# Straight-line streams with carried tails, and local exponentials taken per head pair, in a kernel of group norm, attention and routed experts

## The chip, the core and the metric

One core of one Trainium2 chip runs one program. The metric is the device time of an execution in microseconds (us). TensorE multiplies (its weight loads are listed apart as PEld), VectorE (DVE) and ScalarE (ACT) move results out of PSUM and do the pointwise work, GpSimd (POOL) does some pointwise work and issues indirect DMAs, and SyncE (SP) issues the plain DMAs. Each engine works through its own instructions in order, and waits on semaphores for the others.

## The reference

Input are 4 batches of 256 channels by 1024 positions. Three parts follow each other:

```
x = x + wo(softmax(q k^T / 16) v)            full attention of the group-normed x, per batch, 1024 x 1024
t = t + out([ln(local), ln(glob)])           8 heads of 32: local has a window of +-16 tokens, glob goes over 16 global tokens
t = t + sum of two experts of 8              top two by gate logits, weights by softmax, silu(x W) * (x V) then W2
```

The routing logits come out of the second part's output projection, so the list of the tokens of each expert is only complete when the last batch has gone through the second part.

## The kernel before

The first two parts are done batch by batch (B is 4), the experts after all batches, in 71 tiles of 128 tokens. Every engine runs the same two generators: `full(b)` (first part of batch b, L660 on TensorE, L1115 on ScalarE, L1349 on VectorE) and `mix(b)` (second part and routing, L750, L1170, L1449, and L526 on GpSimd). A generator is cut into steps by `yield`, and `weave` (L125) runs one step of `full(b + 1)` or of `mix(b)` at a time, by the string `WEAVE` (L121). So on each engine the order is written out by hand: 31 steps of full attention of the next batch among 36 steps of local attention of this one. `full(0)` runs alone first. The three woven turns are a hardware loop (`Fori`, L1007, L1252, L1784, L578, and L485 on SyncE). `mix(3)` runs alone after the loop.

Steps of `full`: gm and gv (group norm statistics over the partitions), g0 g1 and v0 v1 (projections), S0 to S7 (1024 scores of a tile of 128 tokens each), T0 to T7 (transposes of the probabilities), O0 to O7 (probabilities times values), X0 X1 (transposes of the normed result).

Steps of `mix`: s1 k0 k1 (scores of the global tokens, keys), q0 q1 (queries), w0 to w3 (windowed values), t1 and ax (global tokens), then 16 blocks of 64 tokens. Block i has L(i) (scores of four head pairs, 96 wide), the softmax, LT(i) (transposes), and every two blocks LP (probabilities times values). After the blocks come a2t, gl and lt1 (the global branch and the norms), U0 to U7 (output projection, whose result VectorE adds up in `combine`, L1624), and routing: `norm_last` (L1637, norm of the token rows), `choose` (L1652, the top two), rk0 and rk1 on TensorE (`ranks`, L940, counts per expert), `enter` (L1670, positions in the lists), each for four tiles at a time. GpSimd then scatters 16 sets of entries to the lists by indirect DMA (L567). Rows normed for the experts go to `xr`, which shares memory with the queries `QM`, and SyncE's `keep` (L475) stores them.

PSUM is four tensors: `full` and `mix` have two each and take them in turn, so an entry of the order must be drained before the entry after next can be written (`freed`, L111).

The softmax of a block (four pairs of 96) before: VectorE adds the band and takes the maximum (L1494, L1498), GpSimd subtracts it (L537), ScalarE takes the exponential of all 384 in one instruction (L1199), VectorE sums (L1503) and inverts (L1504), GpSimd multiplies (L542).

At the end of a batch all 36 steps of `mix(b)` are done before `mix(b + 1)` or `full(b + 2)` issues anything. SyncE loads the next `xin` (L488) only after `keep` of the batch before has landed (L482).

## Time and profile before

| | |
|---|---|
| time, three runs | 1676.01, 1680.82, 1680.77 us; median 1680.77 |
| the profiled execution | 1678.18 us, its span 1676.4 us, mean granted clock 0.923 |
| PE, PEld busy | 1425.9 us (85%), 1206.8 us (72%) |
| DVE, ACT, POOL busy | 835.4 (50%), 438.5 (26%), 583.1 us (35%) |
| full(0) and preparation | 0 to 130 us |
| three woven turns | 130 to 778 us |
| mix(3) alone, expert lists | 778 to 974 us |
| experts | 974 to 1676 us |

The span goes from the first to the last instruction; the execution's time has 1.8 us more around it. Shares are means over stretches with different limits, so the stretches have to be read one by one. A clock of 1.00 is 2.4 GHz for TensorE and 0.50 is 1.2 GHz.

### The profile page before, as it was taken

What the parts mean: (1) busy time and instruction counts of PE and PEld (TensorE: products, weight loads), DVE (VectorE), ACT (ScalarE), POOL (GpSimd) and SP (SyncE); (2) the same over time, 40 slices, a digit from 0 to 9 for tenths busy, and PEclk for the clock granted to TensorE, in tenths of its full rate; (3) what the DMA queues carried; (4) which work ended last, traced back from release to release, by engine and by line L of the source; (5) the groups of instructions that cost most, each with busy time, mean ns of one, the idle gap of its engine ahead of it and who ended that gap; (6) DMA issues with size and microseconds to landing.
All of it is one profiled execution on the core that took longest, in us unless ns stands there. A gap on an engine that the chain in (4) does not pass through costs nothing.

```text
span 1676.4 us, 29744 instructions
## 1 busy us (share of the span) xinstructions
PE 1425.9 (85%) x8556; PEld 1206.8 (72%) x8557; DVE 835.4 (50%) x2342; ACT 438.5 (26%) x774; POOL 583.1 (35%) x397
## 2 busy tenths in 40 slices
PE   5979898579998398996785179999989999999997
PEld 5766788437887177883674168888877888888886
DVE  4544567835677446776378523333333333333333
ACT  1313243122332123331141022222222222222221
POOL 1002131141310412303246365225777775552211
PEclk9979899879899798998897589999999999999999
DMA  6000000040000300002200424111333324121111
GB/s 183 1 26 26 1 2 1 1 102 1 1 1 1 87 16 1 1 1 50 77 1 1 97 62 108 30 26 28 101 94 101 100 33 110 23 32 28 29 17 17
DMA packets 63020, 67.69 MB, mean 40 GB/s; under 512 B 20928, under 2 KB 55232, under 8 KB 62880
## 3 DMA queue, kind: packets, MB, share of 16 engines
q1 hardware_dynamic: 36992, 47.50, 9.7%
q0 software_dynamic: 15680, 18.69, 6.9%
q10 hardware_dynamic: 10224, 0.08, 0.3%
q8 instruction: 50, 0.82, 0.2%
q14 instruction: 74, 0.61, 0.1%
HBM read 48.22 MB, written 18.30 MB: 40 GB/s over the span
## 4 chain that ended last, share of the span: by engine, by line
PE 64%; DVE 13%; issue 6%; DMA 6%; POOL 3%; ACT 2%; POOLq 1%; DVEq 0%; SPq 0%; ACTq 0%
PE ps L657 38%; PE ps L911 3%; PE ps L1063 3%; DMA normed_rows<-shared 3%; PE ps L765 2%; PE ps L774 2%; POOL WS L585 2%; PE ps L729 2%; PE ps L733 1%; PE ps L730 1%; PE ps L815 1%; PE ps L718 1%; DVE shared L1494 1%; PE ps L803 1%; PE ps L1040 1%
## 5 line engine op out<-in xcount | busy, mean ns | idle before, releaser
L657 PE MATMUL ps<-WS,XTh 128*128 x1136 | 390.4, 404 | 9.5 <-POOL WS L589 8.3
L1872 DVE TENSOR_TENSOR HB<-SA,ps 128x512 f32<-128x512 f32 x142 | 97.7, 688 | 397.8 <-ACT SA L1271 397.8
L657 PEld LDWEIGHTS ps<-WS,XTh 128*128 128x128 f32 x1136 | 215.9, 190 | 56.2 <-issue 10.7
L657 PE MATMUL ps<-WS,HTh 128*128 x1136 | 238.2, 294 | 0.3 <-issue 0.3
L657 PE MATMUL ps<-WS,XTl 128*128 x568 | 226.0, 398 | 0.0
L1271 ACT ACTIVATE SA<-ps 128x512 f32<-128x512 f32 x142 | 84.9, 598 | 433.1 <-PE ps L657 433.1
L621 POOL DMA_INDIRECT out_tokens<-YB,YI x71 | 113.3, 1595 | 208.5 <-DVE YB L1882 150.0
L657 PEld LDWEIGHTS ps<-WS,HTh 128*128 128x128 f32 x1136 | 185.3, 190 | 0.5 <-issue 0.5
L537 POOL TENSOR_TENSOR shared<-shared,lmx 128x384 f32<-128x384 f32 x64 | 52.9, 826 | 315.8 <-DVE lmx L1498 315.1
L657 PE MATMUL ps<-WS,HTl 128*128 x568 | 160.2, 282 | 0.0
L567 POOL DMA_INDIRECT expert_lists<-ent,posi x64 | 62.4, 975 | 215.5 <-DVEq L1699 197.5
L657 PEld LDWEIGHTS ps<-WS,XTl 128*128 128x128 f32 x568 | 108.3, 191 | 18.8
L612 POOL DMA_INDIRECT XB<-normed_rows,EN x71 | 69.8, 983 | 131.7 <-issue 46.0
L589 POOL TENSOR_TENSOR WS<-raw,WS 128x2048 f32 (+1 forms) x24 | 110.4, 4599 | 5.8 <-POOL WS L585 5.5
L657 PEld LDWEIGHTS ps<-WS,HTl 128*128 128x128 f32 x568 | 108.4, 191 | 0.0
L585 POOL TENSOR_TENSOR WS<-raw,zeros 128x2048 f32 (+1 forms) x24 | 93.7, 3904 | 15.6 <-SPq L498 10.2
L1876 DVE TENSOR_TENSOR HTl<-ps,HTh 128x512 fp32r<-128x512 f32 x142 | 97.1, 684 | 0.9 <-ACT HTh L1275 0.9
L1063 PE MATMUL ps<-ident,HB 128*128 128x128 f32 x568 | 85.9, 274 | 0.0
L1063 PEld LDWEIGHTS ps<-ident,HB 128*128 128x128 f32 x568 | 71.4, 141 | 19.6 <-issue 0.4
L1275 ACT ACTIVATE HTh<-ps 128x512 fp32r<-128x512 f32 x142 | 84.3, 594 | 1.7 <-PE ps L1063 1.7
L1140 ACT ACTIVATE xin<-ps,sms 128x1024 f32<-128x1024 f32 x32 | 35.7, 1116 | 129.2 <-DVE sms L1409 123.9
L729 PE MATMUL ps<-Vph,PTh 128*128 128x256 f32 x256 | 65.3, 293 | 4.2 <-ACT PTh L1156 2.4
(305 smaller groups left out, 2663.0 us busy)
## 6 DMA issues: line engine op xcount, KB each, us to landing
raw<-in_W SPq DMA_DIRECT2D x16, 1024.0 KB, 8.9
raw<-in_V SPq DMA_DIRECT2D x8, 1024.0 KB, 8.5
xin<-in_x SPq DMA_DIRECT2D x4, 1024.0 KB, 5.7
xb<-in_xtok SPq DMA_DIRECT2D x4, 1024.0 KB, 5.6
out_tokens<-tb SPq DMA_DIRECT2D x4, 1024.0 KB, 8.1
normed_rows<-shared SPq DMA_DIRECT2D x4, 1024.0 KB, 13.5
EN<-expert_lists ACTq DMA_DIRECT2D x71, 1.0 KB, 1.7
XB<-normed_rows,EN POOLq DMA_INDIRECT x71, 2.8
```

The lines of the kernel that those rows point to most:

```text
L567: pool.indirect_dma_start(out=lists, out_offset=bass.IndirectOffsetOnAxis(ap=posi[:, t, s:s + 1], axis=0), in_=ent[:, t, s, :].bitcast(I32 ...
L585: pool.tensor_tensor(to[0], raw[:, k, :], zeros[:, 0:1].to_broadcast([P, WSIZE]), ALU.add).then_inc(hi_ready, 1)
L589: pool.tensor_tensor(to[1], raw[:, k, :], to[0].bitcast(F32), ALU.subtract).then_inc(lo_ready, 1)
L612: pool.indirect_dma_start(out=XB[:, k, :], out_offset=None, in_=xs, in_offset=bass.IndirectOffsetOnAxis(ap=EN[:, k, 0:1], axis=0)).then_in ...
L621: pool.indirect_dma_start(out=out, out_offset=bass.IndirectOffsetOnAxis(ap=YI[:, k, :], axis=0), in_=YB[:, k, :], in_offset=None, compute_ ...
L657: mm = pe.matmul(to, left[l], right[r], start=(k == 0 and n == 0), stop=(k == last and n == 2))
L729: pe.matmul(ps[:, 0:C], PTh[:, t, :], Vph[:, t, :], start=(t == 0), stop=False)
L1063: mm = pe.transpose(bank_h[h][:, t * P:(t + 1) * P], HB[:, h, t * P:(t + 1) * P], ident[:, :])
L1271: act.activation(SA[:, h, :], psums[h][:, 0:512], ACT.Silu).then_inc(silu_done, 1)
L1275: act.activation(HTh[:, u, h], psums[2][:, 512 * h:512 * h + 512].rearrange("p (t n) -> p t n", t=4), ACT.Copy).then_inc(ht_hi, 1)
L1872: dve.tensor_tensor(HB[:, h, :], SA[:, h, :], psums[h][:, 512:1024], ALU.mult).then_inc(hb_done, 1)
L1876: dve.tensor_tensor(HTl[:, u, h], psums[2][:, 512 * h:512 * h + 512].rearrange("p (t n) -> p t n", t=4), HTh[:, u, h].bitcast(F32), ALU.su ...
```

## The change

The four loops over batches become straight code on all engines, run by one string `ORDER` over three streams: f (`full`), m (`mix` without routing) and r (the new `route`). The streams run on from batch to batch, so the tail of one batch can stand behind the head of the next. Semaphore counts and PSUM turns come from a `Plan` made from that string. Routing takes all eight tiles at once in batches 0 to 2 (`ROUTES`), four at a time in batch 3. Written out, the middle of a turn's start is: U6 U7 | norm_last | choose | s1 k0 k1 | gm | gv | q0 q1 | g0 g1 | rk0 (weigh) | enter | w0 w1 | v0 v1 | t1 w2 w3 ax | S0 S1 | L0 L1 sm L2 L3 | T0 | LT0, and its end: T7 | U0 U1 | O7 | U2 U3 | X0 | U4 U5 | X1. (Before, the end was: T7 | U2 U3 | O7 | U4 U5 | X0 | X1 | U6 U7 rk0 | rk1.)

The local softmax: the maximum comes out negated, ScalarE takes the exponential of each head pair with it as bias and lets it accumulate the row sum. GpSimd's subtraction and VectorE's sum fall away. The scales go into the operands beforehand.

```diff
-def mix_jobs(): ...
+def mix_steps(b):
+    extra = {0: ["kv"], 1: ["qk"], 2: ["vm"], 3: ["gg"], 11: ["a2_0"], 12: ["a2_1"], 13: ["lt0"]}
+    steps = [["s1", "k0", "k1"], ["q0", "q1"], ["w0", "w1"], ["t1", "w2", "w3", "ax"], ["L0", "L1", "sm", "L2", "L3"]]
...
+    return steps + [[f"U{t}", f"U{t + 1}"] for t in range(0, NT, 2)] + [[]]
+def route_steps(b):
+    return [step for j in range(ROUTES[b]) for step in ([], [f"rk{j}"], [])]
+ROUTES = [1, 1, 1, 2]
+FIRST = "mfmfmfmmffmmfmffmmmmfmfmfffmfmmmfmmmmfmmfmmfmffmfmfffmmffmffffmfm"
+TURN = "mmrmffmfrrmfmfmfmffmmmmfmfmfmmmmfmfmfmmmfmmfmfmfmfmfmffmffmfmffmffmfmf"
+LAST_TURN = "mmrmrmrmmmmmmmmmmmmmmmmmmmmmmmmmmmmmmmmmmrrrrrr"
+ORDER = "f" * (5 + 3 * NT + 2) + FIRST + TURN + TURN + LAST_TURN
...
-        xr = shared2[:, 0:NT * C].rearrange("p (t c) -> p t c", t=NT)
+        xr = Vw[:, NB - NT:NB, :]
...
-            with sp.Fori(0, B - 1) as b:
-                sp.wait_ge(full_done, FULL.done(b, f"T{NT - 1}"))
-                sp.dma_start(xin[:, :, :], x_v[:, bass.ds(b + 1, 1), :, :].rearrange("p o c n -> p (o c) n")).then_inc(x_loaded, 16)
-                sp.wait_ge(tb_biased, b + 1)
-                sp.dma_start(xb[:, :, :], xt_v[:, bass.ds(b + 1, 1), :, :].rearrange("p o t c -> p (o t) c")).then_inc(xb_loaded, 16)
-                keep(b)
+            load_channels(1)
+            load_tokens(1)
+            for b in range(1, B - 1):
+                load_channels(b + 1)
+                keep(b - 1)
+                load_tokens(b + 1)
+            keep(B - 2)
...
@@ gpsimd, mix
-                pool.wait_ge(rows_kept, b + 1)
-                pool.tensor_tensor(tb[:, :, 0:C], xb[:, :, :], outb[:, :].unsqueeze(1).to_broadcast([P, NT, C]), ALU.add).then_inc(tb_biased, 1)
-                def sub(i):
-                    pool.tensor_tensor(Ls[:, k], Ls[:, k], lmx[:, k].unsqueeze(2).to_broadcast([P, PAIRS, KB]), ALU.subtract).then_inc(lsub_ready, 1)
+                for _ in range(3):
+                    yield
...
+                if b > 0:
+                    pool.wait_ge(rows_stored, b * 32)
+                pool.tensor_tensor(tb[:, :, 0:C], xb[:, :, :], outb[:, :].unsqueeze(1).to_broadcast([P, NT, C]), ALU.add).then_inc(tb_biased, 1)
...
@@ gpsimd, route
+                for j in range(ROUTES[b]):
+                    yield
+                    yield
+                    pool.wait_ge(entries_ready, b + (j + 1))
+                    for t in range(n * j, n * (j + 1)):
+                        for s in range(TOPK):
+                            pool.indirect_dma_start(out=lists, out_offset=bass.IndirectOffsetOnAxis(ap=posi[:, t, s:s + 1], axis=0),
+                                                    in_=ent[:, t, s, :].bitcast(I32), in_offset=None).then_inc(scattered, 16)
+                    yield
...
@@ scalar
                 def local_exp(i):
-                    act.wait_ge(lsub_ready, b * NB + (i + 1))
-                    act.activation(Ls[:, i % 4], Ls[:, i % 4], ACT.Exp, scale=SC1).then_inc(lexp_ready, 1)
+                    k = i % 4
+                    act.wait_ge(lmax_ready, b * NB + (i + 1))
+                    for r in range(PAIRS):
+                        ins = act.activation(Ls[:, k, r, :], Ls[:, k, r, :], ACT.Exp, bias=lmx[:, k, r:r + 1], accum_out=lsm[:, k, r:r + 1])
+                    ins.then_inc(lexp_ready, 1)
...
-                act.wait_ge(rows_kept, b + 1)
...
+                for j in range(ROUTES[b]):
+                    n = NT // ROUTES[b]
+                    act.wait_ge(xs_ready, b + (j + 1))
+                    for t in range(n * j, n * (j + 1)):
+                        act.activation(xr[:, t, :], tb[:, t, 0:C], ACT.Identity, bias=nm[:, t:t + 1], scale=rs[:, t:t + 1]).then_inc(xr_ready, 1)
...
@@ vector
-                    link(dve.tensor_reduce(smx[:, i:i + 1], ps[:, :], AX.X, ALU.max))
-                    dve.tensor_scalar(sms[:, i:i + 1], smx[:, i:i + 1], -SC0, None, ALU.mult).then_inc(smax_ready, 1)
+                    dve.tensor_reduce(sms[:, i:i + 1], ps[:, :], AX.X, ALU.max, negate=True).then_inc(smax_ready, 1)
...
-                    dve.tensor_reduce(lmx[:, k], Ls[:, k], AX.X, ALU.max).then_inc(lmax_ready, 1)
+                    dve.tensor_reduce(lmx[:, k], Ls[:, k], AX.X, ALU.max, negate=True).then_inc(lmax_ready, 1)
...
-                    link(dve.tensor_reduce(lsm[:, k], Ls[:, k], AX.X, ALU.add))
                     dve.reciprocal(lrc[:, k], lsm[:, k]).then_inc(lrec_ready, 1)
...
+                for t in range(0, NT, 2):
+                    combine(t)
+                    combine(t + 1)
+                    yield
+                n = NT // ROUTES[b]
+                for j in range(ROUTES[b]):
+                    norm_last(n * j, n * (j + 1))
+                yield
+            def route(b):
+                for j in range(ROUTES[b]):
+                    choose(j)
+                    yield
+                    weigh(j)
+                    yield
+                    enter(j)
...
+                    yield
```

`weigh` is what stood at the end of `norm_last` and in the middle of `enter`: the logit differences are scaled, and rk0 is drained. On all engines `weave(full(b + 1), mix(b))` inside `Fori` gives way to `for _ in steps: pass` over the one written-out order. VectorE's own writing of four of the eight `xr` tiles (L1648) goes to ScalarE.

## Rows read from the trace of the kernel before

**Rows 1.** Busy time by stretch: length, PE, PEld, DVE, ACT, POOL, PEclk, DMA share, GB/s
```profile
157.15:305.83 148.68, 134.73 (x961) 119.50 (x962) 99.91 (x249) 48.86 (x85) 25.86 (x32) 0.97 0.00 1
305.83:377.76 71.93, 40.93 (x126) 23.97 (x124) 38.73 (x177) 14.41 (x19) 24.76 (x18) 0.76 0.25 60
377.76:531.72 153.96, 140.95 (x961) 125.08 (x962) 99.96 (x248) 48.86 (x85) 25.85 (x32) 0.92 0.00 1
...
752.79:802.45 49.66, 29.70 (x89) 16.72 (x87) 28.82 (x147) 10.16 (x16) 16.86 (x17) 0.86 0.23 43
```

**Rows 2.** Timeline of the first turn from batch to batch: start us, us, engine, line
```profile
308.65 0.16 DVE L1425 RECIPROCAL srec<-ssum 128x1 f32<-128x1 f32 x1
...
313.58 0.48 DVE L1629 SCALAR_TENSOR_TENSOR tb<-ps,rs_mix,tb 128x264 f32<-128x264 f32 x1
...
315.08 0.47 DVE L1629 SCALAR_TENSOR_TENSOR tb<-ps,rs_mix,tb 128x264 f32<-128x264 f32 x1
...
321.17 0.36 DVE L1641 BATCH_NORM_AGGREGATE mv_last<-st_last 128x2 f32<-128x6 f32 x4
...
324.14 0.16 DVE L1645 TENSOR_TENSOR gd<-gd,rs_last 128x4 f32<-128x4 f32 x1
...
328.62 0.37 DVE L1657 MAX8 m<-tb 128x8 f32<-128x8 f32 x4
...
330.77 0.61 PE L945 MATMUL ps<-ohs,tri 128*128 128x32 f32 x2 [10.90 <-DVE ohs L1668]
...
336.35 6.40 PE L765 MATMUL ps<-xnT,QK 128*128 128x512 f32 x8 [4.54 <-issue]
...
342.83 1.23 DVE L1466 TENSOR_REDUCE smx<-ps 128x1 f32<-128x1024 f32 x1
...
357.15 2.47 DVE L1366 BATCH_NORM_STATS2 st_full<-xin 128x6 f32<-128x512 f32 x4 [10.68 <-DMA xin<-in_x]
...
360.10 0.59 PE L673 MATMUL ps<-mv_full,gavg 128*128 128x2 f32 x2 [10.49 <-DVE mv_full L1369]
...
370.06 0.28 PE L677 MATMUL ps<-gvv,gavg 128*128 128x2 f32 x2
...
377.76 0.49 PE L657 MATMUL ps<-hTh,M0h 128*128 128x512 f32 x1 [0.43 <-DVE hTl L1389]
```

**Rows 3.** Timeline of TensorE in the first woven turn: queries and windowed values
```profile
142.50 7.11 PE L765 MATMUL ps<-xnT,lqT 128*128 128x512 f32 x16
...
149.59 7.13 PE L774 MATMUL ps<-lvT,xnT 128*96 128x256 f32 x32
```

**Rows 4.** ScalarE's groups from 130 to 950 us: count, busy us, mean ns, idle before
```profile
L1210 ACT ACTIVATE shared<-ps 96x512 f32<-96x512 f32 x64 | 37.8, 590 | 41.2 <-PE ps L896 40.9
L1199 ACT ACTIVATE shared<-shared 128x384 f32<-128x384 f32 x64 | 33.2, 518 | 55.7 <-POOL shared L537 55.7
L1140 ACT ACTIVATE xin<-ps,sms 128x1024 f32<-128x1024 f32 x24 | 26.8, 1116 | 101.5 <-DVE sms L1409 101.5
...
L1140 ACT ACTIVATION_READ_ACCUMULATOR xin<-ps,sms 128x1 f32 x24 | 4.6, 192 | 0.0
...
L1235 ACT ACTIVATE ge<-gd 128x4 f32<-128x4 f32 x8 | 1.6, 206 | 96.8 <-DVE gd L1645 96.8
```

**Rows 5.** VectorE's groups in the same stretch
```profile
L1503 DVE TENSOR_REDUCE lsm<-shared 128x4 f32<-128x384 f32 x64 | 34.7, 543 | 0.0
```

**Rows 6.** Timeline of mix(3) alone: one round of two blocks, LP to LP
```profile
854.02 2.05 PE L911 MATMUL ps<-shared,Vw 96*128 96x128 f32 x16
...
856.11 0.76 ACT L1219 ACTIVATE loT<-ps 32x256 f32<-32x256 f32 x2 [0.71 <-PE ps L911]
...
859.14 2.05 PE L911 MATMUL ps<-shared,Vw 96*128 96x128 f32 x16
```

**Rows 7.** Chain that ended last, at the end of the lists (start us, us, what)
```profile
934.39 1.00 POOL expert_lists L567
...
953.36 4.69 DMA expert_lists<-ent,posi
```

More of the change, by code:

```diff
@@ L136, in constants, with woven, batches, upto @@
+SLOTS = 2
+LAST = 13
+PLAN = Plan(ORDER)
+def woven(**streams):
+    def batches(stage):
+        for b in range(B):
+            yield from stage(b)
+    left = {s: batches(stage) for s, stage in streams.items()}
+    for s in ORDER:
+        next(left[s])
+        yield s
+def upto(steps, n):
+    for _ in range(n):
+        next(steps)
 def constants():
@@ L1005, in _ @@
             pe.wait_ge(pre_dve, 6)
-            with pe.Fori(0, B - 1) as b:
-                weave(full(b + 1), mix(b))
-            alone(mix(B - 1))
+            for _ in steps:
+                pass
             pe.wait_ge(fields_ready, 1)
```

477 lines of the change are left out of this document (217 added, 260 removed).

## The prediction

> **What bounds the kernel now.** I read the busy times by stretch first. A woven interior, from g0 to the last O, takes 148.7 or 154.0 us with TensorE busy for 134.7 to 141.0 of them: TensorE sets its length. Between two interiors lies a turn of 71.9 us in which TensorE is busy for only 40.9, at a mean clock of 0.76 [rows 1]. The second turn repeats it; the third, into mix(3) alone, takes 49.7 us to its w0 with 29.7 busy. So I read the first turn's timeline. The reader should see three waits of TensorE in it [rows 2]: 10.90 us for VectorE's tail (norm_last, xr, enter, choose) before rk1; then 4.54 us put down to issue, where the engines go back to the head of their loop; then 10.49 us before gm, whose statistics wait for xin. Its load stands in SyncE's queue behind the store of the rows. The experts after 974 us are not touched.
>
> **The turns in the new order.** I count from E, the end of O7 on TensorE (305.8 in the first turn).
>
> VectorE first. From the reciprocal after O7 to the first U drained after the norm are 4.9 us, so it reaches U2 at E+5.2. One U takes 1.5 (313.58 to 315.08) [rows 2]: six of them 9.0, and the copy of X1 about 1.2 (1024 columns from PSUM, as for s1's maximum), so U7 is added up at E+15.4. norm_last took 3.0 for four tiles (321.17 to 324.14); its chain of small operations does not grow with tiles, so eight cost 3.4. choose took 2.1 for four (328.62 to rk1), for eight 3.0. s1's maximum is 1.23 [rows 2]. It is ready at E+23.1.
>
> TensorE meanwhile: U2 to U7 and X0, X1 are done by E+12. s1 takes the PSUM place of U6, free at about E+13.4; half of q's 7.1 is 3.5 for s1 and again for k0 [rows 3], so k0 ends at E+20.5. k1 needs s1's place, hence ScalarE's exponential of s1: 1.1 plus the read of its sum 0.2 [rows 4] after E+23.1, so k1 starts at E+24.4. **This wait of 4 us is what takes the place of the old ones.** After a wait of that kind I charge half a projection at half clock, 1.7, as s1 took 6.40 instead of 3.5 after the old one [rows 2]: k1 ends at E+29.6. Behind it VectorE takes the statistics of xin, by now loaded: xin waits in the new SyncE order for T7 only. That is 2.5, and done at E+28.2, so gm follows k1, gv 1.7 later, q0 q1 end at E+38.5, and from gv to g0 are 7.7 (370.06 to 377.76) [rows 2]: g0 starts at E+39.2.
>
> Old and new hold different work: the old stretch has w0 w1 (7.1) [rows 3], the new one U2 U3 (2.4 by the same timeline's pace, estimated from q's). On equal work the new turn is 39.2 + 7.1 - 2.4 = 43.9 against 71.9: **28.0 us less, twice**. The third turn has no gm: q0 waits for k1's drain (1.2), q ends at E+38.3, less 2.4 is 35.9 against 49.7: **13.8 less**. Both ends of the unknown: no wait before k1 and no slow clock would give 5.7 more in each turn; a VectorE tail 5 us longer than counted takes 5 from each.
>
> **What hides the moved steps.** enter (about 4 us on VectorE) now comes after g0 g1 are drained, near E+48 to 52, while TensorE does w0 w1 and v0 v1 until E+58; t1 needs w0 drained, which VectorE does at E+53.5. Without that cover it would cost up to 4 per turn. GpSimd's scatter moves with it: 16 issues at (953.36-934.39)/15 = 1.26 [rows 7] are 20.2, E+52 to E+73, then the residual add (about 4.5), done at E+77. Behind it in GpSimd's queue stands the first normalization of a block, which LT0 waits for; its row sum comes at about E+82, since ax, S0 S1 and the first L lie before it. So it costs nothing, with 5 us to spare. SyncE's keep is issued after the next xin and before the next xb; its rows are due at E+23, its landing well before window(2), which now waits for it.
>
> **The exponentials.** One of 384 takes 518 ns; four elements take 206, so 0.82 ns an element, 0.28 for 96; a bias as a pointer adds some 0.07 (1024 with bias: 1116 against 206 + 0.82 x 1020 = 1043) [rows 4]. With the read of the accumulator, 192, four pairs cost 4 x 0.54 = 2.2 if nothing overlaps, and 1.2 if the reads vanish behind the next one. I take 1.55: rows issued back to back overlap by about 0.1 at each seam, and there are eight. So ScalarE pays 1.03 more in each of 64 blocks; GpSimd's 0.83 and VectorE's sum, 0.54 [rows 5], go. In the chain of one block this is about equal. In mix(3) alone it is not: a round of two blocks takes 5.12 (854.02 to 859.14) [rows 6], and ScalarE's own work in it becomes 2 x 0.59 + 2 x 1.55 + 0.76 = 5.0 [rows 4, 6], to which some 0.6 for LP's end comes, as its drain cannot start before: 5.7. Five such rounds cost 2.9: **3 more**. In the interiors ScalarE is busy for 49 of 149 us and gets 16.5 more; S, T and O lie between most LT and LP. I charge 1 per interior, and credit 1.8 twice where S0 S1 now cover two VectorE waits before sm and L2: **-0.6 in sum**. The ends are -3 and +5 for each interior.
>
> The Trainium skill (ScalarE: Activation LUTs, What ACT_TABLE_LOAD costs) speaks against splitting: it gives an activation with a pointer bias 280 ns + 0.833 ns an element, back to back 93 ns less. That would make four pairs about 1.16 us without the sum's reads, and the round 5.1: the 3 us above would be none. The trace's separate rows for the accumulator's read are why I do not take it.
>
> **The end of the lists.** In batch 3 the two norm_last and choose(0) come before the first enter. Against the old order enter(0) gains 1.9 (choose(0) no longer between two U) and the xr rows 1.4, and loses a norm_last of 3.0, choose(0) 2.0 and a wait for rk0 of about 1.5. The scatter, on the chain from 934.39 to 953.36 and its landing [rows 7], starts about 2.7 later: **+2.7**. Scales, negated maxima and the semaphores without loops cost nothing: the preparation's multiplications replace copies, and in full(0) TensorE has work meanwhile.
>
> **Sum.** The profiled execution took 1678.2: -56.0 - 13.8 - 0.6 + 3 + 2.7 = -64.7, so 1613.5. The median shown is 2.6 above that execution; I say 1615. About 0.3%, or 5 us, is what a measurement of this kernel can tell from no change.
>
> **Rivals.**
> - *ScalarE becomes the clock (slower).* If every block's extra ScalarE time reaches TensorE, because LT(i+1)'s copy stands behind the exponential of block i+3, the price is 1.03 x 64 = 66: 1615 - 3 - 3 + 66 = 1675, no change. With the upper price of four pairs (2.2) it is 1.7 x 64 = 109: 1718, slower. It decides from 1.1 us exposed per block. For it: LT's copy waits in order, and mix(3) alone has no slack [rows 6]. Against: an interior leaves ScalarE two thirds idle [rows 1]. Chance 0.05, half of it slower, half within the bound.
> - *VectorE's tail is the new wait.* If enter or the drains behind it hold t1 and v, or GpSimd's scatter runs past E+82 and holds LT0, each turn gives back up to 9: 1615 + 27 = 1642. For it: VectorE is busy for 38.7 us of a turn [rows 1], and none of that is removed. Chance 0.2.
> - *The interiors shrink too.* If VectorE's relief (0.54 x 64 = 35 us) comes off waits of TensorE, half of it gives 1597. For: about 14 us of an interior are not TensorE's [rows 1]. Against: these are short waits on several engines. Chance 0.13.
> - *The overlap fails.* If heads issue no earlier, as a PSUM place or xin still waits for the old tail, only the 4.5 of the loop and the load's wait go: about 15 per turn for two, 1650. Chance 0.04.
> - The forecast has 0.58.
>
> So the range is 1597 to 1643: from the third rival's half to the second's full price, which takes in the ends given for turns and interiors; the other two rivals lie outside. Faster 0.95, same 0.025, slower 0.025, both last from the first rival.
>
> **What would show it.** Right: in the new turns no TensorE wait for ohs or mv_full, one of about 4 us before k1 and a stretch from O7 to g0 near 39 us; four activations of about 0.35 with reads in a block; rounds of mix(3) alone of 5.7; the first scatter of the last batch some 2.7 later against its U7. Wrong: interiors above 155 us with LP waiting for L1210's copies (ScalarE), LT0 waiting for GpSimd, or turns above 50.

## The result, and the profile after

The kernel after takes 1575.86 us (median of 4, 1574.54 to 1577.06) against 1680.8: a ratio of 0.9381, 95% interval 0.9361 to 0.9401. The forecast said faster, and 1615, with 1597 to 1643; the time lies 21 us below that range. The profiled execution took 1574.54 with a span of 1572.6, so the span fell by 103.8 where the sum said 64.7. 39 us were missed, and the trace says where.

First the busy times of the kernel after by stretch, as in [rows 1]: three interiors (g0 to the last O), each with the turn behind it (last O to the next g0, the third time to w0), and the two parts of mix(3) alone: LT0 to LT15, and from there to U7.

```profile
core 0: us, PE busy (x) PEld busy (x) DVE busy (x) ACT busy (x) POOL busy (x), PEclk, DMA share, GB/s
151.08:292.76 141.68, 129.69 (x950) 115.55 (x951) 87.99 (x221) 64.70 (x197) 17.77 (x17) 0.99 0.03 8
292.76:331.81 39.05, 31.23 (x98) 16.83 (x95) 30.22 (x120) 12.87 (x19) 0.00 (x0) 0.91 0.16 54
331.81:477.93 146.12, 138.41 (x985) 123.19 (x986) 90.80 (x242) 67.26 (x201) 37.80 (x34) 0.96 0.05 16
477.93:516.98 39.05, 30.14 (x98) 16.64 (x96) 30.73 (x123) 12.87 (x19) 0.00 (x0) 0.96 0.16 54
516.98:664.39 147.41, 139.97 (x985) 124.33 (x986) 90.91 (x242) 67.33 (x201) 37.68 (x34) 0.95 0.03 8
664.39:703.62 39.23, 31.27 (x96) 17.84 (x96) 24.83 (x117) 11.76 (x18) 1.97 (x2) 0.91 0.16 54
...
730.80:785.08 54.28, 48.06 (x354) 41.66 (x355) 29.91 (x82) 33.36 (x135) 12.98 (x16) 0.87 0.10 35
785.08:823.46 38.38, 23.38 (x96) 18.85 (x95) 29.75 (x69) 2.61 (x6) 24.21 (x6) 0.73 0.00 1
```

The second turn and the third interior of the kernel before, which [rows 1] leave out, are

```profile
531.72:603.77 72.05, 40.23 (x126) 23.67 (x124) 38.96 (x177) 14.30 (x19) 24.45 (x18) 0.79 0.25 60
603.77:752.79 149.02, 135.07 (x961) 119.71 (x962) 99.81 (x248) 48.85 (x85) 25.85 (x32) 0.97 0.00 1
```

Beside these and [rows 1] the reader sees two things. The turns are 39.05, 39.05 and 39.23 us: the sum had 39.2 for the first two. But the interiors are shorter as well, although two of them now hold w0 w1. On equal work (the prediction's own: w0 w1 7.1 us, U2 U3 2.4) the 103.8 us stand so:

| part | forecast, us | measured, us | how |
|---|---|---|---|
| up to the second g0 | 0 | -6.1 | 157.15 to 151.08 |
| three interiors | -0.6 | -23.5 | 451.7 to 435.2, less 2 x 7.1, plus 3 x 2.4 |
| three turns | -69.8 | -69.3 | 193.6 to 117.3, plus 2 x 7.1, less 3 x 2.4 |
| mix(3) from w0 to U7 | +3 | -2.1 | 122.0 to 119.8 |
| U7 to the first expert | +2.7 | -3.3 | 49.8 to 46.5 |
| experts | 0 | +0.4 | 702.2 to 702.6 |

What the interiors lost is told by two columns. A stretch less TensorE's busy time is its waits: 14.0, 13.0 and 14.0 us before [rows 1], 12.0, 7.7 and 7.4 after, 13.8 less in sum. The other 9.7 are TensorE's own time for the same work, 2.6 of it in the first interior, 7.2 in the second and nothing in the third; the granted clock was 0.97, 0.92 and 0.97 and is 0.99, 0.96 and 0.95. The waits of the second interior by line (us in total, times, longest) in the kernel before:

```profile
PE ps L871 <- DVE a L1552: 2.2, 1, 2.2
PE ps L824 <- DVE shared L1494: 1.8, 1, 1.8
PE ps L815 <- DVE suT L1511: 1.7, 1, 1.7
...
PE ps L896 <- ACT shared L1210: 1.2, 2, 0.6
```

and in the kernel after (L841 is the old L824, L832 the old L815):

```profile
PE ps L832 <- DVE suT L1524: 1.7, 1, 1.7
...
PE ps L841 <- DVE shared L1508: 0.7, 1, 0.7
PE ps L913 <- POOL shared L560: 0.7, 1, 0.7
```

The wait of LT (L896) for ScalarE's old copies and that of lt0 (L871) for the last global score are gone, and sm (L824) waits 0.7 instead of 1.8 for VectorE, which adds the band to the scores of block 0 and so empties the place that sm takes. The prediction credited 1.8 for the wait before sm and 1.8 for one before L2, and no clock. That second wait is in fact L3's, for suT, whose place L3 takes, and its 1.7 is the same before and after, in all three interiors.

The first turn of the kernel after, TensorE's timeline, shows what the sum foresaw:

```profile
309.30 3.60 PE L782 MATMUL ps<-xnT,lkT 128*128 128x512 f32 x8
316.75 6.31 PE L782 MATMUL ps<-xnT,lkT 128*128 128x512 f32 x8 [3.86 <-ACT shared L1194]
322.90 0.28 PE L690 MATMUL ps<-mv_gn,gavg 128*128 128x2 f32 x2
324.11 0.35 PE L694 MATMUL ps<-gvv,gavg 128*128 128x2 f32 x2 [0.93 <-DVE gvv L1391]
```

No wait for the ranks is left, and none before gm for the statistics; k1 waits 3.86 us for ScalarE's exponential of s1 (4 foreseen) and then runs 2.7 us longer than k0 (1.7 foreseen).

### The profile page after: what moved, and what is told of

The parts are those of the page before. It is cut to its first block, busy times and chain, and to the rows that moved or that the text cites. A ratio compares the mean times of both kernels' runs of the same rounds, so it can differ in the third digit from the quotient of the medians.

```text
span 1572.6 us, 28189 instructions
## 1 busy us (share of the span) xinstructions
PE 1401.6 (89%) x8544; PEld 1190.1 (76%) x8545; DVE 770.3 (49%) x2133; ACT 507.5 (32%) x1235; POOL 532.2 (34%) x333
## 4 chain that ended last, share of the span: by engine, by line
PE 69%; DVE 14%; issue 4%; POOL 3%; ACT 3%; DMA 2%; POOLq 2%; DVEq 0%; SPq 0%; ACTq 0%
PE ps L674 40%; PE ps L928 4%; PE ps L1082 3%; PE ps L791 3%; PE ps L782 3%; POOL WS L607 2%; PE ps L746 2%; PE ps L750 2%; PE ps L747 2%; PE ps L832 1%; PE ps L735 1%; PE ps L913 1%; DVE tb L1644 1%; PE ps L820 1%; PE ps L1059 1%
## 5 line engine op out<-in xcount | busy, mean ns | idle before, releaser
L674 PEld LDWEIGHTS ps<-WS,XTh 128*128 128x128 f32 x1136 | 215.7, 190 | 57.7 <-issue 12.0
L560 POOL TENSOR_TENSOR shared<-shared,lrc 128x384 f32<-128x384 f32 x64 | 52.8, 827 | 283.2 <-DVE lrc L1517 283.2
L1216 ACT ACTIVATE shared<-shared,lmx 128x96 f32<-128x96 f32 x256 | 92.1, 363 | 28.2 <-DVE lmx L1512 28.2
```

Of the source, the lines that this page charges most:

```text
L674: mm = pe.matmul(to, left[l], right[r], start=(k == 0 and n == 0), stop=(k == last and n == 2))
L1216: ins = act.activation(Ls[:, k, r, :], Ls[:, k, r, :], ACT.Exp, bias=lmx[:, k, r:r + 1], accum_out=lsm[:, k, r:r + 1])
```

## The experiments

Labels that begin with a are edits of the kernel after, those with b of the kernel before. Ratios are to the kernel before, measured again beside each run; its median was 1676.2 to 1680.8 us in the six sessions, so a difference of 4 to 6 us between two times of different sessions is known only roughly.

### The softmax alone: taken out of the kernel after, put into the one before

```diff
-    for r in range(PAIRS):
-        ins = act.activation(Ls[:, k, r, :], ..., ACT.Exp, bias=lmx[:, k, r:r + 1], accum_out=lsm[:, k, r:r + 1])
+    act.wait_ge(lsub_ready, b * NB + (i + 1))
+    act.activation(Ls[:, i % 4], Ls[:, i % 4], ACT.Exp).then_inc(lexp_ready, 1)
```

(with GpSimd's subtraction and VectorE's sum back; the second run is the reverse edit in the kernel before.)

> The kernel after, with the local softmax of before put back: GpSimd subtracts the maximum, ScalarE takes one exponential of 384 elements, VectorE sums the row; streams and order stay new. Open is where the 41 us came from that the forecast did not have, above all the interiors (148.7 to 141.7, 154.0 to 146.1 and 149.1 to 147.4 us, the last two with the 7 us of w0 w1 in them). Theory A, the exponentials: two hand-overs less in a block took TensorE's short waits and its half-clock stretches away; then each interior here is 6 to 10 us longer than after, the stretch of mix(3) alone from LT0 to LT15 about 2 us shorter, and the time 1593 to 1603 us. Theory B, the new order of steps: interiors stay within 3 us of after, time 1572 to 1584. The turns (39.05 us from O7 to g0) stay by either.

> The kernel before with only the new local softmax (four exponentials a block with the negated maximum as bias and the row sum accumulated; the scale folded into q). Theory A: TensorE's waits before LT and L shrink, the interiors fall by 5 to 9 us each, mix(3) alone grows by 2, the time is 1657 to 1668 us. Theory B: interiors within 3 us of before, time 1676 to 1688. The prediction's own terms for this part (+3, and -0.6 in the interiors) say 1683. The turns stay at 72 us by either; the step from the last scatter to the first expert stays near 20 us.

Measured: 1581.37 (0.9429, 0.9413 to 0.9445), 5.5 above the kernel after; interiors 142.7, 149.0 and 148.7, so 1.0, 2.9 and 1.3 longer; LT0 to LT15 of mix(3) 53.5, 0.8 shorter. In the kernel before: 1674.27 (0.998, 0.9965 to 0.9994), 4.2 less; interiors 148.0, 148.6 and 153.4. Theory A falls: the softmax gives 4 to 6 us in all, and 5.2 of the 23.5 of the interiors. The price of four pairs is read from ScalarE in mix(3) of the kernel after:

```profile
757.82 0.76 ACT L1237 ACTIVATE loT<-ps 32x256 f32<-32x256 f32 x2 [0.71 <-PE ps L928]
...
759.10 0.36 ACT L1216 ACTIVATE shared<-shared,lmx 128x96 f32<-128x96 f32 x1
759.37 0.19 ACT L1216 ACTIVATION_READ_ACCUMULATOR shared<-shared,lmx 128x1 f32 x1
759.46 0.36 ACT L1216 ACTIVATE shared<-shared,lmx 128x96 f32<-128x96 f32 x1
...
760.53 0.58 ACT L1228 ACTIVATE shared<-ps 96x512 f32<-96x512 f32 x1
...
763.25 0.76 ACT L1237 ACTIVATE loT<-ps 32x256 f32<-32x256 f32 x2 [0.71 <-PE ps L928]
```

One pair starts 0.36 us after the other: the read of 0.19 starts 0.09 before the end of its exponential and ends 0.10 behind the start of the next, so it adds nothing. From 759.10 to the next copy at 760.53 a block takes 1.43 (1.55 foreseen), and a round 763.25 - 757.82 = 5.43 (5.7 foreseen, 5.12 before [rows 6]).

### The order and the carried tails

a_no_carry gives every interior the order of before and finishes a tail before the next head; a_no_carry_first does the latter in the new order; b_first_order puts that order into the kernel before.

```diff
-ORDER = "f" * (5 + 3 * NT + 2) + FIRST + TURN + TURN + LAST_TURN
+ORDER = "f" * (5 + 3 * NT + 2) + (WEAVE + "rrr") * 3 + "m" * 36 + "rrrrrr"     # a_no_carry
+ORDER = "f" * (5 + 3 * NT + 2) + (FIRST + "mmrrr") * 3 + "m" * 36 + "rrrrrr"   # a_no_carry_first
-WEAVE = "mfmfmfmfmffmmfmfmmf..."
+WEAVE = FIRST + "mm"                                                           # b_first_order
```

> The kernel after with the interior order of before and each batch's tail (U, last norm, choosing, ranks, entries) finished before the next head starts; straight code, the exponentials and the negated maxima stay new, and so does SyncE's order of loads. Theory 1 (the prediction's): the wait for VectorE's tail is worth about half of a turn's gain, the loop's issue gap 4.5 and the load's wait 10.5 the rest, so a turn from O7 to g0 is 72 - 4.5 - 10.5 = 57, less up to 5 by half-clock, the third turn about 47, and the time 1576 + 2 x 13 + 10 = 1612 (1602 to 1622). Rival 1: the load's wait is hidden anyway, and the tail carries everything: turns of 67, time 1640 or more. Rival 2: with the load early the tail costs nothing: turns within 5 us of after, time below 1590. Theory B on the interiors (the new order shortens them) expects here interiors 5 to 9 us longer than after on equal work; theory A expects them short.

> The kernel after with its own order of steps in every interior (the string FIRST, as it already stands in the first one), but each batch's tail finished before the next head starts, and w0 w1 back in the turn. It parts the order from the carried tails. Seen so far: without the carry and with the order of before, 1614.7 us, interiors 148.0, 147.6 and 151.8, turns 47.1, 53.0 and 40.8. Theory: in straight code with the new softmax the order takes about 6 us off every interior, of which 2.4 is U2 U3, now behind the last O: interiors 141 to 143, turns 2 to 4 longer (49 to 56), the time 1603 to 1610; the carry itself then brings the other 27 to 34. Rival: the carry also made the interiors short (w0 w1, which VectorE empties, stand where TensorE waited), so here they are 145 or more and the time stays at 1612 to 1618.

> The kernel before with one string changed: its interior takes the order in which the new kernel mixes the steps of full(1) and mix(0) (the string FIRST, and the two last steps of mix behind it); loop, turns, softmax and queues stay. Seen so far: with the order of before the interiors stay at 148 to 152 us whatever the softmax. Theory B: the order alone takes 5 to 7 us off each interior (141 to 144 us), as two waits of TensorE for VectorE before sm and L2 and the half-clock stretches behind them go: 15 to 20 us, the time 1658 to 1664. Rival: the order only gains together with the softmax or the straight code; interiors within 2 us of 148.5, time 1672 or more.

Measured: a_no_carry 1614.71 (0.9634, 0.961 to 0.9659), a_no_carry_first 1598.96 (0.9527, 0.9504 to 0.955), b_first_order 1667.83 (0.9953, 0.993 to 0.9976). The busy times by stretch, as above, of a_no_carry:

```profile
149.85:297.88 148.03, 134.29 (x961) 119.39 (x962) 89.90 (x225) 64.78 (x197) 17.73 (x17) 0.97 0.02 8
297.88:344.93 47.05, 35.70 (x120) 21.86 (x120) 32.34 (x141) 16.17 (x22) 16.62 (x16) 0.89 0.15 46
344.93:492.55 147.62, 133.99 (x961) 119.10 (x962) 89.92 (x225) 64.79 (x197) 23.17 (x19) 0.97 0.05 15
492.55:545.57 53.02, 37.21 (x122) 22.41 (x120) 36.63 (x141) 16.17 (x22) 20.26 (x17) 0.87 0.15 44
545.57:697.34 151.77, 138.81 (x961) 123.27 (x962) 89.98 (x225) 64.78 (x197) 17.74 (x17) 0.93 0.02 7
```

and of a_no_carry_first:

```profile
152.20:295.40 143.20, 131.21 (x950) 116.89 (x951) 87.99 (x221) 64.69 (x197) 17.78 (x17) 0.98 0.03 8
295.40:349.20 53.80, 37.72 (x133) 22.62 (x131) 38.56 (x144) 16.18 (x22) 20.51 (x17) 0.90 0.13 40
```

The time of a_no_carry lies where its theory 1 put it, but by luck: the turns are shorter than its 57 and the interiors longer.

With the order of before the interiors are long in every kernel; with the new one they take 143.2 to 144.4 in a_no_carry_first, without the 2.4 of U2 U3, which come back in the turn. Put into the kernel before, the order makes interiors of 145.3, 146.7 and 145.3, so on equal work only 1 us less than 148.7 in two of them, and no less in the other; in sum they are 7 less than those of the kernel before, as none is as long as its 154. That falls short of theory B. One reading is that order, softmax and straight code each shorten a wait that another one then ends; no run shows it. The medians put the order at 15.7 us; the two profiled executions differ by 6.8 in span, and that of a_no_carry was the fastest of its four (1607.96 to 1618.17).

The turn of 53.8 also holds a collision. GpSimd adds the residual while VectorE makes h for g0, both from SBUF to SBUF:

```profile
342.45 6.71 DVE L1404 TENSOR_TENSOR hTl<-xin,hTh 128x1024 fp32r<-128x1024 f32 x2 [0.41 <-ACT hTh L1140]
...
343.46 4.62 POOL L568 TENSOR_TENSOR tb<-xb,outb 128x2048 f32<-128x2048 f32 x1
...
349.22 0.80 PE L674 MATMUL ps<-hTh,M0h 128*128 128x512 f32 x1 [4.90 <-DVE hTl L1404]
```

VectorE's two instructions take 6.71 instead of 2.36 us, and TensorE waits 4.90 before g0. The second turn repeats it; a_no_carry has it in its second turn only (53.0 against 47.1 in the first). In the kernel after and in all other runs h takes its 2.4. So the order's part in the two profiled executions is nearer to 11 than to 6.8, an estimate with one more collision, 4.35, added.

The carry is worth the 23.1 from 1598.96 to 1575.86, of which about 9 (twice 4.35, an estimate) is this collision, which it avoids by moving GpSimd's addition. It empties the turns of the tail. It also comes with another order inside the second and third interior (`TURN` in place of `FIRST`): the waits are 12 us in each interior of a_no_carry_first (143.20 - 131.21) and in the first one of the kernel after, 7.7 and 7.4 in its other two. w0 w1, which the carry moves into these two interiors, fill about 2 of these 4.4: a_k_first_rows below, with the order of `TURN` but w0 w1 back in the turn, has waits of 9.4 and 9.6 there, and by line they differ from those of the kernel after in one only, LT0's wait for GpSimd, 0.7 in the second interior of the kernel after:

```profile
PE ps L913 <- POOL shared L560: 2.4, 1, 2.4
```

### The load of xin, and the loop

b_unrolled writes the loop out (each `with engine.Fori(0, B - 1) as b` becomes `for b in range(B - 1)`); b_unrolled_xin also moves one load in SyncE's queue ahead of the rows' store; a_xin_late puts it behind that store's issue in the kernel after, without a wait for the landing, a_no_carry_sp brings the whole old queue back without the carry.

```diff
 # b_unrolled_xin, SyncE, in the loop
+    if b + 2 < B:
+        sp.wait_ge(full_done, FULL.done(b + 1, f"T{NT - 1}"))
+        sp.dma_start(xin[:, :, :], x_v[:, b + 2, :, :]).then_inc(x_loaded, 16)
     keep(b)
 # a_xin_late
-    load_channels(b + 1)
     keep(b - 1)
+    load_channels(b + 1)
```

> The kernel before with its loop over the first three batches written out, nothing else. Theory 1: the 4.54 us that the trace puts down to issue at each return to the head goes, and some half-clock behind it, twice: 9 to 13 us, the time 1668 to 1672. Rival: the gap was only part of the wait for VectorE's tail or is as long in straight code (instructions have to be fetched either way): no change, 1676 to 1682.

> The kernel before in straight code (1673.7 us, turns of 72.4 and 73.0), with one load moved: the next batch's channels are loaded as soon as T7 is done, ahead of the store of the last batch's rows. In straight code the 4.54 us of the loop's return are gone from the turn and the wait for the statistics has grown from 10.49 to 16.53 instead. Everything undone but the inner order of the tail gave 1641.7 and turns of 58. Theory: this load alone is what the 30 us left open are: gm waits 0 to 3 us, turns of 54 to 60, the time 1638 to 1650; the loop's return and the new order inside the tail only decide whether the load is seen. Rival: the tail's own work takes the place of the load's wait, turns stay above 65 and the time above 1660.

> The kernel after with SyncE's order of before for one load: the next channels (xin) are loaded behind the store of the last batch's rows, whose tail ends about 23 us after the last O, instead of ahead of it. Theory (the prediction's step): the statistics then wait for the load, gm comes 8 to 11 us later and holds TensorE in the two turns: O7 to g0 is 47 to 50 us instead of 39, half-clock behind it adds 1 to 3, and the time is 1593 to 1602. Rival: the rows' store is issued early enough, or q0 q1 and the rest cover the wait: turns below 42 us, time below 1582.

> The kernel after with its order of steps in every interior and the tails not carried (1599.0 us, turns 53.8, 54.0 and 41.4), and now with SyncE's queue of before too: the rows of a batch are stored and have landed before the next channels are loaded. Theory: the load's wait adds up with the tail's, since the load starts at the tail's end: gm comes 8 to 11 us later, two turns of 62 to 66, the time 1615 to 1622; so the early load is worth about 10 a turn in either arrangement (12.4 in all was seen in the kernel after, where q0 q1 covered a part). Rival: without the carry TensorE reaches gm so late that the load has landed: turns within 3 of 54, time below 1606.

Measured: b_unrolled 1673.72 (0.9971, 0.9957 to 0.9984), b_unrolled_xin 1648.27 (0.9831, 0.9812 to 0.985), a_xin_late 1588.26 (0.9472, 0.9427 to 0.9517), a_no_carry_sp 1606.66 (0.9573, 0.9547 to 0.9598). TensorE in the first turn of b_unrolled:

```profile
326.57 0.61 PE L945 MATMUL ps<-ohs,tri 128*128 128x32 f32 x2 [10.88 <-DVE ohs L1668]
...
327.42 5.40 PE L765 MATMUL ps<-xnT,QK 128*128 128x512 f32 x8
...
356.36 0.56 PE L673 MATMUL ps<-mv_full,gavg 128*128 128x2 f32 x2 [16.52 <-DVE mv_full L1369]
```

and in that of b_unrolled_xin:

```profile
324.72 0.61 PE L949 MATMUL ps<-ohs,tri 128*128 128x32 f32 x2 [10.86 <-DVE ohs L1672]
...
338.18 0.35 PE L677 MATMUL ps<-mv_full,gavg 128*128 128x2 f32 x2 [0.19 <-DVE mv_full L1373]
```

The 4.54 us of the loop's return [rows 2] are gone in b_unrolled, s1 follows the ranks at once, and the wait before gm has grown from 10.49 [rows 2] to 16.52: the turn stays at 72.4. The loop's gap was cover for the load. With the load moved the turn is 57.6, the second 57.7, and 25 us go. That is the largest effect of moving a single instruction here. In the kernel after the same load is worth 12.4 us, less than the 17 to 26 expected: late, gm waits 6.35 there and the turns take 47.3 and 47.5. Without the carry it is worth less than expected too, 7.7 us: gm waits 7.76 and 8.90 in the two turns, but with gm late the collision of a_no_carry_first does not happen, and h takes 2.36 again.

The Trainium skill (Runtime: NRT & Kernel Launch, Instruction fetch mechanics) says that a taken branch to a target outside the pages already fetched breaks the sequential prefetch of instructions, and that this is one reason why kernels prefer full unrolling. The trace agrees as far as the gap behind the return vanishes when the loop is written out; that fetching was what the gap held no run here shows, and the time fell by 4.8 us of 1678 only.

### What was left over

Undone one at a time (the order on top of the carry, the loop in the kernel before) the parts sum to 72 of the 105 us between the medians: softmax 5.5, order 15.7, carry 23.1, load of xin 12.4, weights' load 6.1, maxima 4.3, loop 4.8.

```diff
-ROUTES = [1, 1, 1, 2]
+ROUTES = [2, 2, 2, 2]                       # a_no_carry_halves, and in a_all_undone
+(FIRST + "mmrrrrrr") * 3                    # a_no_carry_halves, from a_no_carry_first
+(WEAVE + "rrrrrr") * 3                      # a_all_undone: with the old softmax, maxima and queue of SyncE
     keep(B - 1)
+    sp.wait_ge(rows_stored, 32 * B)         # a_all_undone
```

> The kernel after with its order in every interior and the tails not carried (1599.0), and each batch routed in two halves of four tiles, as before, in place of one of eight: two choosings, two ranks on TensorE, two entries of lists. Theory: the fixed costs of the small operations and one more wait of TensorE for the chosen rows come twice, 4 to 8 us a turn: turns of 58 to 62, the time 1611 to 1623. Rival: only half of it is on TensorE's path, as s1 goes on behind the ranks: turns within 3 of 54, time below 1606.

> Everything named so far undone at once in the kernel after: the old softmax, the maxima in two steps, the interior order of before, no carried tail, SyncE's queue of before with its waits for landing, two halves in each batch. What stays new is the straight code, the rows of the last norm on ScalarE alone, their place, the later residual add, and the order of the small operations inside the tail. Theory: the parts named account for all but 10 us: 1660 to 1676 (the kernel before in straight code took 1673.7). Rival: a part not named carries what the single parts leave open (they sum to 72 of 103): 1640 to 1650.

a_no_carry_halves takes 1618.97 (0.9643, 0.9614 to 0.9672), 20.0 above a_no_carry_first, turns 60.3, 60.0 and 50.5; the routing of eight tiles in one piece is worth at least that much without the carry, since h is not held up in this run, which gives some 9 us back. a_all_undone takes 1641.65 (0.9784, 0.9757 to 0.9811), 32 below b_unrolled: something not named was left in. SyncE's queue in its first turn, and below it that of b_unrolled, show it:

```profile
324.37 0.38 SPq L516 DMA_DIRECT2D out_tokens<-tb  x1
...
331.88 0.38 SPq L507 DMA_DIRECT2D xin<-in_x  x1
```

```profile
331.89 0.38 SPq L480 DMA_DIRECT2D out_tokens<-tb  x1
...
347.88 0.37 SPq L488 DMA_DIRECT2D xin<-in_x  x1
```

The last O ends at 302.5 and 301.4. With the new inner order of the tail (last norm and rows ahead of choosing) the rows are stored 8.6 us earlier, land in 7.5 us instead of 16, and xin, still behind them, is issued 17 us earlier against the last O; gm waits for nothing. The shorter landing goes with the scatters: GpSimd had begun them at 325.29 in b_unrolled, 6.6 us ahead of the store, and at 329.31 in a_all_undone, 4.9 behind it. Rows stored amid the scatters land in 12 to 17 us in the kernel before, those stored ahead of them in 7 to 8 in the kernel after. So the new tail hides the load a second time, and undoing the queue in this arrangement does not bring the wait back. b_unrolled_xin, at 1648.27, says the same from the other side.

### The maxima in two steps

```diff
-    dve.tensor_reduce(sms[:, i:i + 1], ps[:, :], AX.X, ALU.max, negate=True).then_inc(smax_ready, 1)
+    link(dve.tensor_reduce(smx[:, i:i + 1], ps[:, :], AX.X, ALU.max))
+    dve.tensor_scalar(sms[:, i:i + 1], smx[:, i:i + 1], -1.0, None, ALU.mult).then_inc(smax_ready, 1)
```

> The kernel after, with the maxima of S and s1 taken as before: a maximum, then a second instruction on VectorE that negates it, behind a semaphore. Theory (the prediction's: this costs nothing, TensorE has other work): full(0) alone 72.5 to 73.2 us, the interiors within 1 us of 141.7, 146.1 and 147.4, the time 1574 to 1579. Rival: the two instructions fewer made full(0) and the interiors shorter than forecast (the granted clock was at half for 6.8 us of full(0) before and for 3.4 after): full(0) 74 or more, the interiors 1 to 3 longer, the time 1582 to 1590.

Measured: 1580.15 (0.9415, 0.9392 to 0.9438), 4.3 above the kernel after, between the theories, and no more than the sessions differ by. full(0) alone is 73.2 against 72.45: 0.75 for eight maxima. The interiors are 0.3, 1.9 and 0.9 longer, and one turn 3.3 longer with the granted clock at 0.84.

### The way from the lists to the experts

b_raw_first has SyncE issue the loads of the second expert's weights ahead of the wait for the last rows' landing; a_raw_late holds them until the scatters have landed:

```diff
 # b_raw_first, in outline
     keep(B - 1)
-    sp.wait_ge(rows_stored, B * 32)
...
     load_weights(1)
+    sp.wait_ge(rows_stored, B * 32)
 # a_raw_late
     sp.wait_ge(lo_ready, PARTS * e)
+    if e == 1:
+        sp.wait_ge(scattered, B * 16 * NT * TOPK)
     load_weights(e)
```

> The kernel before with one wait of SyncE moved: after the last batch's rows are stored, the loads of the second expert's weights (3 MB) are issued at once, and the wait for the rows' landing comes behind them instead of ahead. Before, these loads were issued at 954.5 us, and the list entries that the first tile of the experts needs (issued at 959.4) landed 7.6 us later; in the kernel after the loads were issued at 834.8, 27.8 us ahead of the entries, which landed in 3.5 us. Theory: the collision cost the 8.5 us by which the way from the last scatter to the first expert's matmul fell (19.9 to 11.4): here it is 11 to 14, less what the last rows then land later, and the time 1671 to 1675. Rival: the direct waits (on the scatters and the rows, without a hop over another engine's semaphore) did it: the way stays 19 to 21 and the time 1678 within 2.

> The kernel after with one wait added on SyncE: the second expert's weights are loaded only when all scatters have landed, thus beside the loads of the list entries. Theory of the collision: the way from the last scatter to the first expert's matmul goes from 11.4 back to 18 to 21 us, the time up by 6 to 9 if the weights still come in time for the second expert: 1582 to 1586. Rival (the direct waits): 11 to 13 us and the time within 2 of 1576.

In the kernel before these loads were issued at 954.52, 954.95 and 955.46, between the last scatter [rows 7] and the entries of the first tile:

```profile
959.38 7.61 ACTq L1263 DMA_DIRECT2D EN<-expert_lists  x4
969.50 0.98 POOL L612 DMA_INDIRECT XB<-normed_rows,EN  x1 [15.18 <-DMA EN<-expert_lists]
```

In the kernel after they go 23 us ahead of the last scatter:

```profile
834.81 1.41 SPq L526 DMA_DIRECT2D raw<-in_W  x1
...
838.54 1.01 POOL L592 DMA_INDIRECT expert_lists<-ent,posi  x1 [29.02 <-DVE posi L1720]
...
857.55 0.96 POOL L592 DMA_INDIRECT expert_lists<-ent,posi  x1 [0.30 <-issue]
862.60 3.54 ACTq L1280 DMA_DIRECT2D EN<-expert_lists  x4
865.29 0.98 POOL L629 DMA_INDIRECT XB<-normed_rows,EN  x1 [6.78 <-DMA EN<-expert_lists]
```

and in a_raw_late they stand beside the entries again:

```profile
863.42 3.58 ACTq L1282 DMA_DIRECT2D EN<-expert_lists  x4
871.34 0.98 POOL L631 DMA_INDIRECT XB<-normed_rows,EN  x1 [12.19 <-DMA EN<-expert_lists]
```

From the entries' issue to the first gather are 10.1, 2.7 and 7.9 us. a_raw_late takes 1582.01 (0.9433, 0.9386 to 0.9479), 6.1 above the kernel after, the way from the last scatter to the first expert's matmul 17.2 instead of 11.4: the collision is shown there, a little smaller than forecast. b_raw_first missed: 1674.47 (0.9978, 0.9955 to 1.0002) lies in the theory's range, but its interval takes in no change, and the way is 19.4 instead of 11 to 14. Issued at 941.7, 11 us ahead of the last scatter, the same loads held up the scatters instead: the last one took 10.75 us to land, against 4.69 before [rows 7]. The last of the loads landed at 966.83 there; in the kernel after the last of them landed at 858.11, just as the last scatter was issued, and that one took 4.1. So in these runs the loads cost nothing when they are through by then, and in the kernel after both the early rows and the missing wait for their landing see to that.

### A version that beats both

> The kernel after with k0 k1 ahead of s1 on TensorE and ScalarE, and in the turn q0 q1 ahead of gm and w0 w1 between gv and g0. After, k1 waits 3.9 to 4.2 us in each turn for the exponential of s1, whose place it takes. Theory: with k0 k1 first nothing waits there, the maximum of s1 comes when VectorE's tail is through, and what TensorE does while h is made is w0 w1: O7 to g0 40 to 42 us with w0 w1 in it (33 to 35 on equal work against 39.1), the third turn 34 to 36 to w0, the time 1576 - 2 x 5.5 - 4 = 1561 (1556 to 1567). Rival: the wait only moves, as q1 now takes the place of s1 and the statistics come behind the later s1: gm at E + 33 or later with TensorE idle, and the time within 5 of 1576.

> As the kernel with k0 k1 first, and the last batch's first half normed, chosen and entered between its U (the norm behind U3, choosing before U4, the entries before the last norm). After, the first scatter starts 15.1 us behind U7, in the kernel before 10.0. Theory: the first entries are ready 5 to 8 us earlier against U0, the sixteen scatters (20 us of GpSimd) start then, and the second half's entries are ready within the 10 us of the first eight: from U0 to the first expert's matmul 5 us less than after (66.6), the time 1552 to 1558. Rival: VectorE adds up U4 to U7 later by what choosing and entering take (about 6 us), the second half comes late and GpSimd waits for it: no gain against k0 k1 first, within 2 us.

> The kernel after with k0 k1 ahead of s1, as in the run that took 1585.2 us, where the wait only moved: s1 waited 3.41 us for ScalarE, whose copy of k0 stood behind the eight rows of the last norm, and in the first interior gm, now behind the later s1, waited 6.51. Here the rows come behind k0 and k1 on ScalarE, and in the first interior q0 q1 come ahead of gm. Theory: both waits go, 3.4 in each of three turns and 6.5 to 9 in the first interior's head: 1585 - 10 - 8 = 1567 (1561 to 1573), faster than after. Rival: the turn is held by VectorE's chain, not by the places on TensorE (the maximum of s1 comes behind the tail either way), and what is saved ahead of s1 is waited for behind it: 1574 to 1582, no better than after.

```diff
-    steps = [["s1", "k0", "k1"], ["q0", "q1"], ...
+    steps = [["k0", "k1", "s1"], ["q0", "q1"], ...
-TURN = "mmrmffmfrrm..."
+TURN = "mmrmmffmfrr..."
 # a_k_first_rows, ScalarE: the last batch's rows behind k0 k1; FIRST begins with "mmff" in place of "mfmf"
+    if b > 0:
+        rows(b - 1)
     ps = take("s1")
 # a_k_first_early, from a_k_first
-LAST_TURN = "...mmmmrrrrrr"
+LAST_TURN = "...mmrmrmrmrrr"
```

a_k_first missed: 1585.2 (0.9447, 0.9424 to 0.947), 9 slower than the kernel after. The wait had moved:

```profile
326.93 3.27 PE L782 MATMUL ps<-xnT,QK 128*128 128x512 f32 x7 [3.41 <-ACT kT L1194]
```

as ScalarE copied k0 only behind the eight rows of the last norm; and in the first interior gm, behind the later s1, waited 6.51. a_k_first_early, with the last batch's first half routed between its U, missed too: 1591.7 (0.948, 0.9455 to 0.9505). The first scatter came 5.3 us behind U7 instead of 15.1, but the U took 30.1 us from first to last instead of 23.6 in a_k_first, and the way from the lists to the experts 17.6 instead of 12.7, as the rows' store, and the weights behind it, no longer came ahead of the scatters. With the rows behind k0 k1, a_k_first_rows takes **1563.2 us** (1560.09 to 1566.27), a ratio of 0.9312 (0.9292 to 0.9333), which does not touch the interval of the kernel after:

```profile
294.20:333.40 39.20, 35.28 (x129) 21.10 (x126) 30.34 (x121) 15.84 (x21) 0.00 (x0) 1.00 0.16 54
475.20:517.30 42.10, 37.91 (x129) 23.42 (x128) 31.21 (x124) 15.84 (x21) 0.00 (x0) 0.92 0.15 50
```

These turns hold w0 w1, and TensorE waits 3.9 and 4.2 us in them. On equal work (less 7.1) they are 7.0 and 4.0 shorter than the kernel after's, so the wait before k1 belonged to the places on TensorE and ScalarE, not to VectorE's chain.

## Why the prediction was wrong, by its own steps

- **The turns (-28.0, -28.0, -13.8): right.** 39.05 against 39.2, the wait before k1 3.86 against 4, w0 of the third at 39.23 against 38.3. What was counted was the new path, so it did not matter that the old gap put down to issue was worth nothing by itself while the load was late.
- **The interiors, "-0.6 in sum": the step that failed.** Measured on equal work: -23.5, and so 23 of the 39 us missed (6 more lie ahead of the second g0, 5 in mix(3), 6 at the end of the lists). The prediction charged ScalarE's exponentials 1 us per interior, credited two of VectorE's waits with 3.6 in sum and gave the clock no term. In place of it 13.8 us of waits went, and 9.7 of TensorE's own time. Of the two waits credited only sm's fell; the other stayed. Those that went and were not in the sum are lt0's 2.2 and the 2.3 for ScalarE's copies (1.2 before LT, 1.1 before L) in the second interior, and the same in the third. Shown by runs: going back to one exponential costs the interiors 1.0 to 2.9 each; the order takes about 1 each alone, and more in straight code; the order of `TURN` goes with waits of 7.4 to 9.6 where `FIRST` has 12. How the 23.5 divide among these is not shown.

  The rival "the interiors shrink too" named the place, but halved VectorE's relief of the softmax for its price, over 64 blocks of which 48 lie in the interiors; the softmax was a small part.

  The 7.2 of TensorE's time in the second interior come with a clock of 0.92 before. That is no accident of one execution: of the seven profiled executions with the old order five have one interior of 153 to 154 us at 0.92 or 0.93 (besides the kernel before, b_new_softmax, b_raw_first, b_unrolled_xin and a_all_undone, in the third), a_no_carry has one of 151.8 at 0.93, and only b_unrolled has none (148.5, 149.1, 149.1); with the new order none is longer than 149.2 on equal work. Why the clock falls there stays open.
- **"Scales, negated maxima and the semaphores without loops cost nothing": missed by 6.1 up to the second g0,** and by 4.3 in the whole run with the two-step maxima. Only 0.75 us of full(0) are shown to be the change's. The first g0 came at 26.3 before and at 23.7 to 25.3 in the kernels that leave the beginning as it was, and full(0) took 73.2 instead of 74.6 in b_unrolled too.
- **Mix(3), "+3": a size in its blocks, and the wrong sign for the whole.** LT0 to LT15 grew by 1.8 (52.5 to 54.3) and by 0.8 against the old softmax in the new kernel. Four pairs take 1.43, not 1.55; the prediction's own terms, 2.2 less eight seams of 0.1, give 1.4. But from w0 to LT0 the time fell from 29.7 to 27.2 us and from LT15 to U7 from 39.8 to 38.4, where the waits of the U for VectorE went from 11.1 to 7.5; the sum has no term for either. The Trainium skill (ScalarE: Activation LUTs, What ACT_TABLE_LOAD costs) gives 280 + 0.833 x 96 = 360 ns for one such exponential, an estimate from its figures; the trace's mean is 363. It also says that activations back to back overlap by about 93 ns; the trace agrees, with 0.09 and 0.10 at the two seams that the read of the sum has with its neighbours.
- **The end of the lists, "+2.7": wrong in sign for the whole way.** The scatter did start later behind U7, by 5.1 (10.0 to 15.1), but the way from the last scatter to the first expert fell by 8.5 (19.9 to 11.4), because the weights' load left it. The prediction followed the tail's order to the scatter and not the queue that loads behind it.

The rivals that lay above the forecast did not happen: no LT waits more than 0.7 us for GpSimd in the interiors, and a copy of ScalarE holds L or LT for at most 1.0. Only in mix(3) does LT0 wait 2.6 for GpSimd, and there it waited 3.3 before.

## What to carry to other kernels

When a change removes waits all over a stretch, do not price the two waits that can be named and leave the rest at nothing: the waits before it are an upper bound, the same work at a lower granted clock is a second one, and a good part of both belongs into the range. Follow each load to the store ahead of it in its queue, in both directions: one load behind a store was worth 25 us here, and one batch of loads beside a few small reads 6 to 8. Where a buffer's place makes a matmul wait, look at the order of the engine that empties it before changing the order on TensorE alone. And when a difference is put down to a change of order, look whether an instruction that did not change took longer: here h did, and it was more than a third of what the carry seemed to give.

## What the runs showed of the hardware that was not expected

The same interior of the same kernel took 147.62 us with 13.6 of waits at a mean granted clock of 0.97, and 151.77 with 13.0 of waits at 0.93 (a_no_carry, second and third above): 4 us of difference without one wait more. The mean clock rose where waits went in the turns (0.76 and 0.79 to 0.91 and 0.96) and in the first two interiors (0.97 and 0.92 to 0.99 and 0.96), so a wait removed gave back more than its length there; in the third interior it fell (0.97 to 0.95) although the waits halved. An addition of GpSimd's, 4.6 us from SBUF to SBUF, held up VectorE's `hTl`, which reads two operands from SBUF: the instruction beside it took 5.3 to 5.5 us instead of 1.22 in all three turns in which they met (a_no_carry, a_no_carry_first), and ended 1.1 behind the addition. VectorE's additions that take w out of PSUM, beside the same work of GpSimd in a_no_carry's first turn, took their usual 1.2. Exponentials that accumulate their row sum, 128x96 each, can follow each other every 0.36 us although each has a read of 0.19 behind it. And 3 MB of weights stretched the way of four 1 KB reads from 2.7 to 7.9 us, and the landing of the last scatter from 4.7 to 10.8.
